# Reordering ScalarE and GpSimd work at the first chunk of each block of a Mamba-2 mixer

### What does this kernel compute?

```python
z, xBC, dt = split(u @ W_in.T)                     # 1024, 1280 and 16 columns
xBC = silu(causal_conv4(xBC) + conv_b)             # x (16 heads of 64), B and C (128 each)
dt_s = softplus(dt + dt_bias)
dA = exp(-dt_s * exp(A_log))
def step(state, inp):
    state = dA_t * state + x_t[..., None] * (dt_t * B_t)
    y = einsum('bn,bhpn->bhp', C_t, state)
    return state, y
y = ys + xh * D
yg = y * silu(z)
yn = yg * rsqrt(mean(yg * yg) + 1e-5) * norm_w
out = yn @ W_out.T

x = x + 0.5 * ffn(layernorm(x))
x = x + mixer(layernorm(x))
x = x + 0.5 * ffn(layernorm(x))
```

### What does the change do?

Three lists are reordered; no operation is added or taken out. On GpSimd, in the first chunk of the second block (n = 4), the scaling of the old state no longer waits for VectorE's mask products, and the work behind it doesn't either. On ScalarE, in unit 7, the Silu of the convolution's last channel group comes ahead of the two clamps. On ScalarE, in the first chunk of a block, `rows_hi` comes ahead of groups 2 and 3 of the masks and no longer behind them.

```diff
--- before.py
+++ after.py
@@ -780,10 +780,8 @@
                                 pool.tensor_tensor(xw[:].rearrange("p (h d) -> p h d", d=HD),
                                                    xdt[:].rearrange("p (h d) -> p h d", d=HD),
                                                    each(wd[:, hq], HD), ALU.mult).then_inc(m_xw, 1)
-                            if n and not q:
-                                after(m_M, HG * n + 2, HG * TPB)
+                            if not q:
                                 old_state()
-                                after(m_M, HG * n + 4, HG * TPB)
                             if q >= 1:
                                 rms(n - 1)
                             if 1 <= q < TB - 1:
@@ -1075,11 +1073,11 @@
                                     after(m_yg, 2 * j * TB, 2 * TPB)
                                 for half in range(2 if u < NWU - 1 else 1):
                                     z_out(j, u, half)
+                                    if u == 7:
+                                        conv_out(j * NCH + NCH - 2 + half, NCH - 2 + half)
                                     if (u, half) == (7, 1):
                                         clamp(j * TB, 0)
                                         clamp(j * TB, 1)
-                                    if u == 7:
-                                        conv_out(j * NCH + NCH - 2 + half, NCH - 2 + half)
                         for q in range(TB):
                             n = j * TB + q
                             if q >= 1:
@@ -1102,15 +1100,18 @@
                                 act.activation(ecs[:], pcs, ACT.Exp).then_inc(m_dec, 1)
                             decay(n, 0)
                             decay(n, 1)
-                            if q:
+                            if q == 0:
+                                rows_hi()
+                            else:
                                 y_hi(n - 1, (1,))
                                 squares(n - 1)
                             for g in range(2, HG):
                                 clamp(n, g)
                                 decay(n, g)
-                            rows_hi()
                             if q == 0:
                                 z_out(j, NWU - 1, 1)
+                            else:
+                                rows_hi()
                             if q == TB - 2 and (i, j) != (BATCH - 1, BPB - 1):
                                 unit_hi((j + 1) * NWU)
                     if i == BATCH - 1:
```

### Where does the old version spend its time?

One profiled execution on the slowest core, in us unless ns is written; L12 is line 12 of the kernel. 1 busy time (PEld: TensorE's weight loads), 2 busy tenths in 40 slices (PEclk: granted clock), 3 DMA queues, 4 the chain that ended last, 5 costly groups with the idle time before them and its releaser, 6 DMA issues. The chain is left out here.

```text
span 1451.2 us, 23344 instructions
## 1 busy us (share of the span) xinstructions
PE 1398.3 (96%) x8882; PEld 1203.5 (83%) x8882; DVE 961.1 (66%) x1680; ACT 780.7 (54%) x1289; POOL 822.2 (57%) x496
## 2 busy tenths in 40 slices
PE   6999999999999999999999999989999999999998
PEld 5878999989987777788778779768779999999887
DVE  7674544455546898888879979867845444455466
ACT  4314666666632466677757756745135666666411
POOL 3203888887645445835743763752026878877533
PEclk9999999999999999999999999999999999999999
DMA  8233877787653220021022011016226778777445
GB/s 328 88 133 105 304 266 270 282 289 271 232 171 114 79 86 18 16 73 44 2 63 69 2 44 59 22 39 240 99 71 220 270 293 291 291 274 273 131 129 174
DMA packets 66783, 225.76 MB, mean 156 GB/s; under 512 B 7536, under 2 KB 15728, under 8 KB 65264
## 3 DMA queue, kind: packets, MB, share of 16 engines
q1 hardware_dynamic: 44592, 166.58, 31.9%
q0 software_dynamic: 11360, 37.23, 8.2%
q10 hardware_dynamic: 10720, 20.45, 3.8%
HBM read 187.01 MB, written 37.22 MB: 155 GB/s over the span
## 5 line engine op out<-in xcount | busy, mean ns | idle before, releaser
L651 POOL TENSOR_TENSOR g_lo<-g_raw,g_hi 128x1408 fp32r<-128x1408 f32 x54 | 187.9, 3480 | 95.4 <-ACT g_hi L821 92.8
L651 POOL TENSOR_TENSOR u_lo<-u_raw,u_hi 128x1408 fp32r<-128x1408 f32 x54 | 175.0, 3241 | 40.1 <-ACT u_hi L821 40.1
L681 POOL DMA_INDIRECT xg<-token_x,row_of x78 | 110.3, 1414 | 128.3 <-DVE row_of L1298 111.6
L1854 PE MATMUL bank<-u_hi,xgT 128*128 128x352 f32 x624 | 168.4, 333 | 0.0
L1877 PE MATMUL bank<-d_hi,hT 128*128 128x512 f32 (+1 forms) x468 | 158.3, 392 | 4.7 <-DVE hT L1153 4.7
L1854 PE MATMUL bank<-g_hi,xgT 128*128 128x352 f32 x624 | 162.7, 323 | 0.0
L1153 DVE TENSOR_TENSOR hT<-bank,hT 128x384 fp32r<-128x384 f32 x78 | 43.4, 557 | 165.8 <-ACT hT L821 165.8
L866 ACT ACTIVATE gate<-bank 128x512 f32<-128x512 f32 (+1 forms) x48 | 28.7, 598 | 209.5 <-PE bank L1805 191.9
L1153 DVE TENSOR_TENSOR d_lo<-d_raw,d_hi 128x1536 fp32r<-128x1536 f32 x54 | 126.9, 2350 | 21.1 <-ACT d_hi L821 13.3
L737 POOL TENSOR_TENSOR w_hl<-w_raw,w_hl 128x1024 fp32r<-128x1024 f32 x35 | 88.8, 2537 | 91.5 <-ACT w_hl L821 91.5
L1822 PE MATMUL bank<-d_hi,hT 128*128 128x512 f32 x352 | 115.8, 398 | 3.8 <-DVE hT L1153 1.6
(11 more groups left out here) (262 smaller groups left out, 3428.4 us busy)
## 6 DMA issues: line engine op xcount, KB each, us to landing
d_raw<-in_w_down SPq DMA_DIRECT2D x54, 768.0 KB, 5.8
g_raw<-in_w_gate SPq DMA_DIRECT2D x54, 704.0 KB, 6.8
u_raw<-in_w_up SPq DMA_DIRECT2D x54, 704.0 KB, 6.9
w_raw<-in_w_in SPq DMA_DIRECT2D x36, 512.0 KB, 3.6
routed_y<-ys ACTq DMA_DIRECT2D x32, 512.0 KB
token_x<-xn SPq DMA_DIRECT2D x8, 1024.0 KB, 6.0
X<-in_x SPq DMA_DIRECT2D x4, 1024.0 KB, 10.7
turned_x<-tmpT SPq DMA_DIRECT2D x16, 256.0 KB, 4.6
```

What stands on the lines that cost most here:

```text
L651: pool.tensor_tensor(half_of(piece, 1, s), raw_at[piece][s % RING][:], half_of(piece, 0, s).bitcast(F), ALU.subtract)\
L681: pool.indirect_dma_start(xg[:, n % XG], None, token_x, bass.IndirectOffsetOnAxis(ap=row_of[:, at:at + 1], axis=0))\
L1854: ins = pe.matmul(dst[:, 0:FE], xgT[:, n % 2, hx, kc], half_of(piece, hw, NS + j)[:, kc], start=(m == 0), stop=(m == 3 * KD - 1))
```

### What were the times without the change?

| | |
|---|---|
| time, median of 3 runs | 1452.83 us (1452.79 to 1453.28) |
| the profiled execution: time, span | 1453.28 us, 1451.2 us |
| TensorE (PE) busy | 1398.3 us, 96% |
| VectorE (DVE) busy | 961.1 us, 66% |
| GpSimd (POOL) busy | 822.2 us, 57% |
| ScalarE (ACT) busy | 780.7 us, 54% |
| mean granted TensorE clock | 0.995 |
| TensorE's waits for y from GpSimd, in all | 11.6 us, 14 times |

### What was expected?

TensorE was taken to bound the kernel, 1398.3 of 1451.2 us busy. First blocks 3.8 us plus second blocks 0.8 us made 4.6 us, less a little slack: 1457.1 us, range 1454.7 to 1458.7 us.

### Did it help?

The kernel now needs 0.67% more time.

| | before | after |
|---|---|---|
| median of 6 runs each | 1452.81 us (1451.37 to 1454.81) | 1462.54 us (1462.43 to 1464.22) |
| span of the profiled execution | 1451.2 us | 1460.3 us |
| mean granted TensorE clock | 0.995 | 0.994 |

The kernel became slower: the ratio is 1.0067, 95% interval 1.0057 to 1.0078. That is 9.7 us, more than twice the 4.3 us that were forecast, and above the range.

What follows compares the result with a forecast made beforehand.

Steps and rivals of the forecast that it cites:

- ScalarE's delay in the first block: First chunk of first blocks: clamps behind the Silu make xw and last mask product some 2 us later; 1.9 us each, 3.8 us.
- ScalarE's delay in the second block: First chunk of second blocks: ScalarE about as late, but its path has slack; inside the +0.4 us per block, 0.8 us.
- GpSimd's edit in the second block: First chunk of second blocks: state scaling may start 1.2 us earlier, xD addition comes earlier; inside the +0.4 us per block.
- The first term: Second block: GpSimd's earlier state scaling, which nobody waits for, would overlap VectorE's first two mask products; no separate size given.
- The second: Second block: earlier adding of xD on GpSimd takes a short wait from VectorE, a gain inside the +0.4 us.
- The strongest other side: ScalarE's delay absorbed before TensorE, only GpSimd's earlier addition counts, in all blocks where TensorE waits for y: 1451.5 us.

### Why was the prediction wrong?

The forecast was 1457.1 us, +4.3 us, slower. The direction held, the size didn't: +9.7 us were measured.

Losses are given here on one stretch of the trace that lies around the edits, once a block: from ScalarE's last z copy ahead of them to TensorE's first transposes of y in the second chunk of the block. It took 16.59 us in first blocks and 17.35 us in second ones before the change.

**The main cause.** Three quarters of the loss, 7.4 us, lie in the first chunk of the second block of each sequence, and there most of it is VectorE standing still while GpSimd reads SBUF. With GpSimd's waits kept and only ScalarE edited, the second blocks lost 1.16 us each, and not 3.52 and 3.87. A chunk has four mask products on VectorE, one for each head group, and each has both of its inputs in SBUF. GpSimd's first wait had kept its scaling of the state behind the second mask product, and its second wait the addition of xD behind the fourth. Without them, GpSimd runs both beside mask products. Two products that take 1.28 us alone took 3.43 us beside the addition, and the fourth ended 0.54 us after it. With the addition cut to half its columns, the addition was 1.08 us shorter and the products 1.07 us; with zeros written in its place and nothing read, they took 1.28 us. The page "SBUF — State Buffer" of the Trainium skill, section "Who interferes with whom", says that a VectorE instruction with two SBUF inputs contends with a GpSimd instruction that reads SBUF and not with one that only writes it. By that rule the measured pattern is what one expects, and the runs agree in both halves.

**ScalarE's delay in the first block: forecast too large, and not set by xw.** The prediction said that the clamps had filled a wait, that behind the Silu they would make both xw and the last mask product about 2 us late, and that TensorE would lose 1.9 us in each first block. 1.38 us were lost, 2.75 us in both in place of 3.8. xw did come 1.75 us later, and TensorE started its product from it 1.6 us later, but that wait doesn't set the loss: with the Silu's move alone xw was as late (8.55 us into the stretch, against 8.56), and the loss was 0.87 us. The loss is the delay of the fourth mask product, 0.88 us in that run and 1.38 us in the full change; behind it VectorE goes without a pause through the copies of the state to y. That product was less late than the 2 us of the forecast because ScalarE still had a wait ahead of the third group's clamps, for TensorE's decay sums, and this took up 0.75 us (timeline of the kernel before):

```profile
558.91 1.14 ACT L1023 ACTIVATE L<-bank,sums 128x128 f32<-128x128 f32 x4 [0.75 <-PE bank L2039]
```

The earlier rows copy, of 0.58 us, then adds 0.51 us by delaying the last masks.

**ScalarE's delay in the second block: said to have slack, and had less.** 0.4 us were given to the whole second block. The ScalarE edits alone cost 1.16 us there. The slack was read from TensorE's last head group. The chain that counts is VectorE's. Its list runs the first two mask products ahead of y, and the 0.97 us for which it had waited there didn't cover the delay: y came 0.44 us later. The delay also moved the last two products under the state scaling, where they took 2.01 us and not 1.28. Together the fourth product ended 1.17 us later, and the addition of xD waits for it.

**GpSimd's edit in the second block: the step that failed.** The prediction saw that the scaling of the state would overlap VectorE's mask products, and gave that no price; and it counted the earlier addition as a gain, since VectorE had waited for it. With the GpSimd edit alone each second block got 2.03 us longer and no first block changed. The first term was put at nothing: taking out the first wait, with both ScalarE edits in, cost 0.98 us in the first sequence and 0.95 us in the second. The second had the wrong sign: VectorE does stop waiting for the addition of xD and saves 0.69 us, but it pays 2.15 us at the masks; with only the second wait put back in the full change, the stretch is 1.38 us shorter in the first sequence and 1.76 us in the second. ScalarE's 1.16 us, the scaling and the addition add up to the whole loss of each second block, 3.52 and 3.87 us, where 0.4 us were forecast. The price stood in the trace of before, in the same chunk (timeline of the kernel before):

```profile
673.89 1.91 POOL L780 TENSOR_TENSOR xw<-xdt,wd 128x1024 f32<-128x1024 f32 x1 [0.64 <-ACT ecs L1102]
674.91 2.04 DVE L1626 TENSOR_TENSOR L<-L,GB 128x512 f32<-128x512 f32 x2
```

GpSimd's xw runs from 673.89 to 675.80, and two mask products beside its end take 2.04 us, not 1.28; one of them took 1.44 us. This xw is there before and after; in the whole trace of before, 15 of the 64 mask products were held up like this, 14 of them by xw. What the waits had bought was to keep GpSimd's next two instructions off the other mask products.

**Alone and together.** In the second block the ScalarE edits cost 1.16 us and the GpSimd edit 2.03 us, 3.19 us in sum; together they cost 3.52 us in the first sequence and 3.87 us in the second. On top of the GpSimd edit the ScalarE edits cost 1.49 us in the first sequence (20.87 against 19.38 us): the first mask product starts 1.03 us later and lies further under xw, 1.91 us long in place of 1.43, and nothing behind it on VectorE has a wait left that could take this up. The 0.36 us that the second sequence loses more are TensorE's clock: VectorE's and GpSimd's instructions ahead of the transposes lie within 0.02 us of where they lie in the first sequence, but TensorE, at a granted clock of 0.50, gets to the transposes later.

**The strongest other side.** A time of 1451.5 us was offered in case ScalarE's delay was absorbed and only the earlier addition counted. Both halves fail: with the GpSimd edit alone the kernel took 1456.96 us, and with the ScalarE edits alone 1456.98 us, against 1451.37 us for the kernel before on the same chip. That time also took the addition to be earlier in all blocks, and the edit moves it in second blocks only.

**What stays open.** The stretches add to 10.1 us, the spans differ by 9.1 us and the medians by 9.7 us. In the trace of after, what lies ahead of the first stretch is 0.6 us shorter than before and what lies behind the last 1.0 us shorter. Between the second and the third stretch it is 0.5 us longer; TensorE is still at its lower clock when that part begins. The cause of the first two differences wasn't followed; runs of one kernel spread by as much.

### What carries over to other kernels?

A wait on GpSimd that protects no data can be there to keep it off VectorE: before taking it out, put GpSimd's SBUF-reading instructions beside VectorE's instructions with two SBUF inputs in the timeline, and charge each overlap nearly the rest of GpSimd's instruction, not a share. An input that comes late isn't yet a loss: TensorE waited 1.48 us for xw, and the loss was set elsewhere. To price it, follow the list of every engine that gets its input late to the next wait that can take the delay up. Work that fills a wait, like the clamps here, is moved behind the wait at its full length, less the waits that its engine still has ahead of it: 2.15 us of clamps made xw 1.75 us late and the fourth mask product 0.88 us.

### What did the runs show of the hardware?

- VectorE's product of 128x512 f32, both inputs in SBUF: 0.68 us alone, 2.83 us when GpSimd's addition of 128x1024 f32 had started 0.44 us ahead of it. In the kernel before, 15 of the 64 mask products took longer than 0.8 us, and each of them ended 0.55 to 0.56 us after the GpSimd instruction that was running when it started (14 times xw, once a TENSOR_TENSOR that writes w_hl); in the full change it is 17 of 64, with the same distance for the scaling and the addition. GpSimd pays as well, when it starts while a product is running: its addition took 2.73 us against 2.37 us, its scaling 2.35 us against 1.90 us. Where the scaling started first (ScalarE edits alone) it kept 1.90 us, and the product that ran into it took 1.41 us. VectorE's y product, which reads PSUM and a small SBUF operand, kept 1.27 us for two beside GpSimd's 1.90 us scaling when only ScalarE was edited.
- TensorE's granted clock fell behind the first long wait of the second block. In the second sequence:

```profile
922.50 2.46 PE L2181 MATMUL bank<-xdt,L 128*64 128x64 f32 x48 [1.95 <-DVE y L1639]
...
925.87 1.12 PE L2181 MATMUL bank<-xdt,L 128*64 128x64 f32 x16 [0.91 <-DVE L L1627]
```

  In these rows of stretches the granted clock stands behind the last bracket, ahead of the DMA share:

```profile
922.00:925.00 3.00, 2.46 (x48) 2.27 (x48) 3.00 (x3) 1.20 (x2) 2.48 (x1) 0.66 0.00 0
925.00:927.00 2.00, 1.13 (x17) 1.01 (x18) 2.00 (x4) 0.00 (x0) 0.26 (x1) 0.50 0.02 4
927.00:929.00 2.00, 2.00 (x14) 2.00 (x15) 2.00 (x5) 1.43 (x6) 0.65 (x1) 0.50 0.00 0
...
931.00:935.00 4.00, 3.82 (x23) 2.90 (x20) 2.75 (x6) 3.97 (x6) 4.00 (x4) 1.00 0.00 0
```

  TensorE had waited 1.95 us until 922.50. A mean of 0.66 from 922 to 925 us means full clock until about 923 and 0.50, the 1.2 GHz level, from there; the wait of 0.91 us came after the fall. By 931 us the clock was 1.00 again, 2.4 GHz. The 48 matmuls behind the first wait took 2.46 us there and 1.62 us in the first sequence, the last 16 1.12 us and 0.69 us; in the first sequence the clock fell only at about 687.5 us, behind all of them. Over the span the mean clock is 0.994 against 0.995, so it doesn't explain the 9.7 us.
